# Linear attention layers: the two batch rows half a layer apart, each engine with an operation order of its own

## What was changed

A step `i` is now one batch row of one layer (`i // 2` the layer, `i % 2` the row), and there are 16 steps. TensorE's program for one step holds the attention part of one row and the MLP of the other row, a few operations of each in turn; the other engines have orders of their own, unrolled, with no hardware loop. Within a step, the two groups `j` of a row stand about half a step apart. Every layer's weights go to one of two buffers. The PSUM banks are shared out anew: q in one bank, k and v in two, the MLP's first product in two instead of four. ScalarE now writes both q + bias + 1 and its exponential straight from PSUM (VectorE wrote the first before), the small bias sums move to GpSimd, and one addition of the final step moves from VectorE to GpSimd. Both layernorms are still applied by VectorE. The final layernorm of row 0 is done while row 1 is still in its last MLP. The arithmetic is otherwise the same.

```diff
-    Wq, Wkv, Wo = sb("Wq", [P, P]), sb("Wkv", [P, 2 * P]), sb("Wo", [P, P])
-    W1, W2 = sb("W1", [P, 512]), sb("W2", [P, 4, D])
-    colA, colB = sb("colA", [P, 3]), sb("colB", [P, 6])
-    rowA, rowB = sb("rowA", [P, 5, P]), sb("rowB", [P, 3, P])
+    Wq, Wkv, Wo = sb("Wq", [P, 2, P]), sb("Wkv", [P, 2, 2 * P]), sb("Wo", [P, 2, P])
+    W1, W2 = sb("W1", [P, 2, 512]), sb("W2", [P, 2, 4, D])
+    colA, colB = sb("colA", [P, 2, 3]), sb("colB", [P, 2, 6])
+    rowA, rowB = sb("rowA", [P, 2, 5, P]), sb("rowB", [P, 2, 3, P])
     rowF = sb("rowF", [P, 4, P])
-    bq1, bk1 = sb("bq1", [P, 1]), sb("bk1", [P, 2, P])
-    sumA, sumB = sb("sumA", [P, P]), sb("sumB", [P, P])
+    bq1 = sb("bq1", [P, 2, 1])
+    sumA, sumB = sb("sumA", [P, 2, P]), sb("sumB", [P, 2, P])
...
+    def where(i, j):
+
+        return i // 2, 2 * (i % 2) + j, 2 * i + j
+
+    def live(i):
+        return 0 <= i < LAST
+
+    def cols(g):
+        return slice(g * 512, (g + 1) * 512)
+
+    def pair(k):
+
+        return ps[:, 1 + k, 0:2 * (P + HL1)].rearrange("p (t n) -> p t n", t=2)
 
     def kslice(g):
...
+            ln_rstd(c, e, ln0, 0)
+            ln_rstd(c, e, ln0, 1)
+            for i in range(LAST + 3):
+                attention_rstd(i - 3, 1)
+                attention_base(i - 2, 1)
+                mlp_base(i - 3, 1)
+                mlp_rstd(i - 3, 0)
+                attention_rstd(i - 2, 0)
+                prepare_a(i)
+                attention_base(i - 1, 0)
+                mlp_rstd(i - 3, 1)
+                prepare_b(i - 2)
+                mlp_base(i - 2, 0)
+                if i == 0:
+                    ln_rstd(c, e, ln0, 2)
+                    ln_rstd(c, e, ln0, 3)
+                if i % 4 == 3 and i // 4 < NG:
+                    shift_rows(i // 4)
...
-                biases(0)
-                biases(1)
-                phi_q(l, 0)
-                phi_k(l, 0)
-                phi_q(l, 1)
-                phi_k(l, 1)
-                biases(2)
-                phi_q(l, 2)
-                phi_k(l, 2)
-                biases(3)
-                states(0)
-                phi_q(l, 3)
-                phi_k(l, 3)
-                divide(0)
-                states(1)
-                divide(1)
-                divide(2)
-                add1(e, l, 0)
-                ln_stats(c, e, lna, 0, l)
-                divide(3)
-                for g in range(1, NG):
-                    ln_apply(c, e, lna, g - 1, l)
-                    add1(e, l, g)
-                    ln_stats(c, e, lna, g, l)
-                ln_apply(c, e, lna, NG - 1, l)
-                for g in range(NG):
-                    e.wait_ge(mlp["down"], l * NG + g + 1)
-                    e.wait_ge(s["base2"], l * NG + g + 1)
-                    e.tensor_tensor(grp(base, g), grp(base, g), bank4(c, 4 + g % 2), ALU.add).then_inc(mlp["out"], 1)
-                    e.wait_ge(mlp["out"], l * NG + g + 3)
-                    ln_stats(c, e, lnb, g, l)
-                    if g:
-                        ln_apply(c, e, lnb, g - 1, l)
-                ln_apply(c, e, lnb, NG - 1, l)
...
+            for i in range(LAST + 3):
+                mlp_norm(i - 3, 1)
+                kv_bias(i - 1, 0, 1)
+                attention_sum(i - 2, 1)
+                attention_stats(i - 2, 1)
+                kv_bias(i - 1, 1, 0)
+                kv_bias(i - 1, 1, 1)
+                attention_norm(i - 2, 1)
+                phi_k(i - 1, 0)
+                phi_k(i - 1, 1)
+                phi_q(i - 1, 0)
+                mask_state(i - 1)
+                if i == 1:
+                    ln_stats(c, e, ln0, 2)
+                    ln_stats(c, e, ln0, 3)
+                divide(i - 1, 0)
+                phi_q(i - 1, 1)
+                if i == 1:
+                    ln_apply(c, e, ln0, 2)
+                    ln_apply(c, e, ln0, 3)
+                mlp_sum(i - 2, 0)
+                mlp_stats(i - 2, 0)
+                attention_sum(i - 1, 0)
+                mlp_norm(i - 2, 0)
+                attention_stats(i - 1, 0)
+                divide(i - 1, 1)
+                attention_norm(i - 1, 0)
+                mlp_sum(i - 2, 1)
+                mlp_stats(i - 2, 1)
+                kv_bias(i, 0, 0)
...
+            def up(i, j, f):
+                if not live(i):
+                    return
+                l, g, n = where(i, j)
+                weights_b(e, l)
+                e.wait_ge(s["h1T"], n + 1)
+                if f >= 2:
+                    e.wait_ge(s["act"], 4 * n + f - 1)
+                elif f:
+                    wait(e, "y2", n if j else 2 * i)
+                else:
+                    wait(e, "act", 4 * n)
+                e.matmul(ps[:, 4 + (f + j) % 2, :], W1[:, l % 2, f * P:(f + 1) * P], h1T[:, cols(g)], start=True, stop=True)\
+                    .then_inc(s["up"], 1)
...
-                turn(0)
-                turn(1)
-                qkv(0)
-                turn(2)
-                qkv(1)
-                turn(3)
-                qkv(2)
-                qkv(3)
-                state(0)
-                attend(0)
-                attend(1)
-                state(1)
-                turn_att(0)
-                attend(2)
-                project(0)
-                turn_att(1)
-                attend(3)
-                project(1)
-                turn_att(2)
-                project(2)
-                turn_att(3)
-                turn2(0)
-                e.wait_ge(s["wB"], l * 64 + 64)
-                up(0)
-                turn2(1)
-                project(3)
-                up(1)
-                turn2(2)
-                down(0)
-                turn2(3)
-                up(2)
-                down(1)
-                up(3)
-                down(2)
-                down(3)
...
+            for i in range(LAST + 2):
+                project(i - 1, 0)
+                up(i - 2, 1, 2)
+                up(i - 2, 1, 3)
+                attend(i - 1, 1)
+                turn(i, 0)
+                down(i - 2, 1)
+                queries(i, 0)
+                turn_att(i - 1, 1)
+                turn2(i - 1, 0)
+                keys_values(i, 0, 0)
+                keys_values(i, 0, 1)
+                up(i - 1, 0, 0)
+                project(i - 1, 1)
+                turn(i, 1)
+                up(i - 1, 0, 1)
+                keys_values(i, 1, 0)
+                keys_values(i, 1, 1)
+                up(i - 1, 0, 2)
+                queries(i, 1)
+                up(i - 1, 0, 3)
+                state(i)
+                turn2(i - 1, 1)
+                attend(i, 0)
+                down(i - 1, 0)
+                turn_att(i, 0)
+                up(i - 1, 1, 0)
+                up(i - 1, 1, 1)
...
+            def query(i, j):
+                if not live(i):
+                    return
+                l, g, n = where(i, j)
+                e.wait_ge(s["q"], n + 1)
+                e.wait_ge(s["bq1"], l + 1)
+                wait(e, "qf", n - 1)
+                e.activation(q1[:, j, :], ps[:, 0, :], ACT.Identity, bias=bq1[:, l % 2, :]).then_inc(s["q1"], 1)
+
+            def exp_query(i, j):
+                if not live(i):
+                    return
+                l, g, n = where(i, j)
+                e.wait_ge(s["q"], n + 1)
+                wait(e, "qf", n - 1)
+                e.activation(qe[:, j, :], ps[:, 0, :], ACT.Exp, bias=colA[:, l % 2, 2:3]).then_inc(s["qe"], 1)
...
+            for i in range(LAST + 2):
+                gelu(i - 2, 0, 0)
+                query(i - 1, 0)
+                take(i - 1, 1)
+                gelu(i - 2, 0, 1)
+                exp_key(i - 1, 0)
+                exp_query(i - 1, 0)
+                exp_key(i - 1, 1)
+                exp_query(i - 1, 1)
+                gelu(i - 2, 0, 2)
+                gelu(i - 2, 0, 3)
+                query(i - 1, 1)
+                take2(i - 2, 1)
+                take_att(i - 1, 0)
+                gelu(i - 2, 1, 0)
+                gelu(i - 2, 1, 1)
+                gelu(i - 2, 1, 2)
+                gelu(i - 2, 1, 3)
+                take(i, 0)
+                take_att(i - 1, 1)
+                take2(i - 1, 0)
```

More of the change, by code:

```diff
@@ L2098, in _ @@
         def _(e):
[L2099 to L2112, removed]
@@ new lines, in prepare_a @@
+            def prepare_a(i):
+                l, k = i // 2, i // 2 % 2
+                if not live(i) or i % 2:
+                    return
+                weights_a(e, l)
+                e.tensor_scalar(rowA[:, k, 3, :], rowA[:, k, 3, :], 1.0, None, ALU.add).then_inc(s["bk1"], 1)
+                e.tensor_scalar(bq1[:, k, :], colA[:, k, 2:3], 1.0, None, ALU.add).then_inc(s["bq1"], 1)
+                e.tensor_tensor(sumA[:, k, :], rowA[:, k, 1, :], rowA[:, k, 2, :], ALU.add).then_inc(s["sumA"], 1)
@@ new lines, in prepare_b, with attention_rstd, mlp_rstd @@
+            def prepare_b(i):
+                l, k = i // 2, i // 2 % 2
+                if not live(i) or i % 2:
+                    return
+                weights_b(e, l)
```

(246 more changed lines are left out.)

284 lines of the change are left out of this document (82 added, 202 removed), and 4 rows, old and new, of the table s.

## The program it belongs to

```python
q = _phi((h @ wq + bq_).reshape(b, s, H, DH))        # _phi(t) = elu(t) + 1, H = 16, DH = 8
k = _phi((h @ wk + bk_).reshape(b, s, H, DH))
v = (h @ wv + bv_).reshape(b, s, H, DH)
kv = jnp.einsum('bshd,bshm->bhdm', k, v)
z = 1.0 / (jnp.einsum('bshd,bhd->bsh', q, k.sum(axis=1)) + 1e-06)
att = jnp.einsum('bshd,bhdm,bsh->bshm', q, kv, z).reshape(b, s, d)
h = h + att @ wo + bo_
h = _ln(h, g1_, be1_)
y = jax.nn.gelu(h @ w1 + c1_, approximate=False) @ w2 + c2_
return (_ln(h + y, g2_, be2_), None)
```

## Baseline

| | |
|---|---|
| time, median of 3 | 2474.89 us (2473.68 to 2476.4) |
| the profiled execution | 2476.87 us, span 2475.0 us |
| TensorE / VectorE / ScalarE / GpSimd busy, whole span | 85% / 70% / 49% / 23% |
| this stage in the trace | from about 1257 us to 1865 us |
| TensorE / VectorE / ScalarE / GpSimd busy, 1250 to 1862 us | 489.36 / 452.46 / 215.76 / 249.05 us |

### Its profile

How to read it: one execution, slowest core, us unless ns; L and a number is a source line. 1 busy time by engine, 2 the same in 40 slices (tenths; PEclk the granted TensorE clock), 3 DMA queues, 4 the chain that set the end, 5 groups by cost and what they waited for, 6 DMA issues and landing times. The chain is left out here.

```text
span 2475.0 us, 42442 instructions
## 1 busy us (share of the span) xinstructions
PE 2092.6 (85%) x15601; PEld 1277.7 (52%) x15601; DVE 1740.0 (70%) x4100; ACT 1216.3 (49%) x2044; POOL 569.4 (23%) x438
## 2 busy tenths in 40 slices
PE   4999999998699999999978888888864678888756
PEld 2677777777444454454446666666643411111344
DVE  5677777775556555655577777777778789999667
ACT  2555455552354445444424334333323389999633
POOL 2323333332300100100024443434431200000221
PEclk9899999999899999999989999999986889999978
DMA  1000000000145434435410000000000040100000
GB/s 61 12 12 12 12 7 12 12 12 7 31 122 146 135 94 122 115 96 143 136 49 22 21 21 10 21 16 17 21 0 0 22 170 18 35 18 18 20 0 18
DMA packets 95704, 112.24 MB, mean 45 GB/s; under 512 B 30460, under 2 KB 69172, under 8 KB 95540
## 3 DMA queue, kind: packets, MB, share of 16 engines
q1 hardware_dynamic: 86323, 109.77, 15.7%
q10 hardware_dynamic: 9216, 0.27, 0.2%
HBM read 99.50 MB, written 10.49 MB: 44 GB/s over the span
## 5 line engine op out<-in xcount | busy, mean ns | idle before, releaser
L2637 DVE TENSOR_REDUCE qc_mx<-ps 128x1 f32<-128x1024 f32 x256 | 298.7, 1215 | 17.7 <-PE ps L2653 17.6
L2612 ACT ACTIVATE qc_E<-ps,qc_mx 128x1024 f32<-128x1024 f32 x256 | 284.7, 1114 | 28.1 <-DVE qc_mx L2637 27.9
L1247 DVE TENSOR_TENSOR mx_sg<-mx_sg,mx_us 128x512 f32<-128x512 f32 x192 | 134.3, 700 | 226.0 <-ACT mx_us L1633 225.7
L1629 ACT ACTIVATE mx_sg<-ps 128x512 f32<-128x512 f32 x192 | 114.6, 597 | 209.0 <-PE ps L1401 208.9
L2653 PE MATMUL ps<-qa_qs,qa_ks 64*128 64x512 bf16 x512 | 155.7, 392 | 54.4 <-ACT qc_E L2612 44.9
L1401 PE MATMUL ps<-mx_zT,mx_w 128*128 128x512 f32 x384 | 197.9, 597 | 2.5 <-DMA mx_w<-in_moe_w 2.5
L1404 PE MATMUL ps<-mx_zT,mx_w 128*128 128x512 f32 x384 | 197.0, 595 | 0.0
L1414 PE MATMUL ps<-mx_sg,mx_w 128*128 128x512 f32 x384 | 195.1, 594 | 1.5 <-DMA mx_w<-in_moe_w 1.3
L2662 PE MATMUL ps<-qc_E,qc_vz 128*32 128x512 f32 x1024 | 140.6, 623 | 5.7 <-DVE qc_vz L2631 2.9
L2653 PEld LDWEIGHTS ps<-qa_qs,qa_ks 64*128 64x128 bf16 x512 | 28.0, 94 | 227.0 <-ACT qc_E L2612 211.4
L1633 ACT ACTIVATE mx_us<-ps 128x512 f32<-128x512 f32 x192 | 114.6, 597 | 50.1 <-PE ps L1404 50.0
(11 more groups left out here) (422 smaller groups left out, 4525.6 us busy)
## 6 DMA issues: line engine op xcount, KB each, us to landing
mx_cb<-mx_rows SPq DMA_DIRECT2D x64, 384.0 KB, 3.5
mx_cb<-mx_rows SPq DMA_DIRECT2D x64, 256.0 KB, 4.0
mx_w<-in_moe_w SPq DMA_DIRECT2D x96, 128.0 KB, 2.1
mx_cb<-mx_rows SPq DMA_DIRECT2D x64, 128.0 KB, 3.7
mx_w<-in_moe_w SPq DMA_DIRECT2D x96, 64.0 KB, 3.6
gdn_Ab<-gdn_blocks SPq DMA_DIRECT2D x16, 256.0 KB, 3.2
la_W<-in_la_W SPq DMA_DIRECT2D x16, 256.0 KB, 2.9
qa_qs<-qk_rows SPq DMA_DIRECT2D x8, 512.0 KB, 4.0
```

Of the source, the lines that this page charges most:

```text
L1247: e.tensor_tensor(sg[:, r, :], sg[:, r, :], us[:, r, :], ALU.mult).then_inc(s["au"], 1)
L2612: e.activation(E[:, t % 3, h, :], slot(u), ACT.Exp, bias=mx[:, u % 8:u % 8 + 1], accum_out=zs[:, u % 8:u % 8 + 1]).then_inc(s["drained"], 1)
L2637: e.tensor_reduce(mx[:, u % 8:u % 8 + 1], slot(u), AX, ALU.max, negate=True).then_inc(s["mx"], 1)
```

## On the chip

The kernel now needs 0.8% less time.

| | before | after |
|---|---|---|
| time, median of 5 | 2476.4 us (2473.68 to 2481.16) | 2456.2 us (2454.0 to 2463.27) |
| span of the profiled execution | 2475.0 us | 2457.9 us (an execution of 2460.02 us) |
| first transpose of the stage to its last addition | 1267.5 to 1864.8, 597 us | 1264.9 to 1847.9, 583 us |

The ratio is 0.992, with a 95% interval of 0.9899 to 0.9942: faster by 20 us, half of what was forecast. The stage itself is 14 us shorter in the two profiled executions, where 40 were forecast, and it starts 2.6 us earlier, where perhaps 2 were.

The account below looks back on a forecast made before the run. TensorE's work bounds a step: 31.1 us plus 1.7 idle; fifteen steps 492 us, two ends about 24 each, layernorm 17, sum 557 against 597: 40 less, perhaps 2 more from starting earlier. Predicted 2433 us, between 2410 and 2460.

Parts of the forecast that it names:

- The waits that the stagger removes: Linear attention stage: TensorE's 19.6 us before k and v products, VectorE's 47.6 us in the MLP, would face other work.
- q's bias: Attention part: VectorE loses the q bias, four times 0.745 us per layer, and ScalarE takes it.
- The floor of 31.1 us of TensorE work per step: Full step of the linear attention stage: at least 31.1 us, half of TensorE's 62.2 us busy per layer.
- The 1.7 us of idle per step: Full step: 1.7 us allowed for waits a fixed order keeps (state, division, 1/sigma), giving 32.8 us against 36.5.
- The 15 steps: Full steps of the linear attention stage, 32.8 us each, 492 us in all.
- The final layernorm after the last MLP normalisation: End of the stage: 17 us instead of 24, with row 0's part done earlier.
- The two parts that run alone: First attention part and last MLP part, bound by their own chains, about 24 us each.
- The strongest way to the other side: Four engines' in-order programs lock, a step takes 36.5 us again, kernel about 2489 us; chance of slower 0.11.
- ScalarE's table loads: Linear attention stage: ScalarE takes some more table loads and has room, being busy 27.5 of 73 us per layer.

## Looking back

### Why the prediction missed the size

The direction was right, the size was not: 42 us were forecast and 20 came. The main cause of what was measured is that staggering the rows removes TensorE's old waits and gives about half of the gain back where VectorE's normalisation and GpSimd's residual base operations run at the same time. Two added waits that keep GpSimd's pairs off most of the normalisations, with all work kept, took the changed kernel from 2456 to 2412 us, 64 below the kernel before. With the base operations cut to 8 of 128 columns in both kernels, the change was worth 45 us (2433 to 2388); with them whole, 20. That the 45 lies near the forecast of 42 is luck: both kernels are then others than those that the forecast was made for.

**The waits that the stagger removes.** The prediction said that TensorE's wait for VectorE before the k and v products, and VectorE's for TensorE in the MLP, would face work of the other kind. Right. Over the whole stage the first fell from 27.5 us to under 2, the second from 76.7 to 23.8. The reason given for the first, that VectorE is the limit of the attention part, was only a part of it: with small base operations in the kernel before this wait was 6.9 us, so the old kernel already paid for meetings there. The stagger freed k's activation (busy 34.0 us before, 20.6 after) and held the normalisations more (108.4 us before, 149.8 after; 72.0 in the kernel before with small base operations). So VectorE, which was to be relieved of q's bias, about 1.5 us a step, stayed busy for 26.6 us a step, against 26.5 before.

**The floor of 31.1 us of TensorE work per step.** It was half of the busy time in 73 us, and a layer took 71.7, not 73, with 30.4 us of TensorE work per half at a mean granted clock of 0.93. In the 14 full steps of the changed kernel it is busy for 29.5 us a step, at 0.97. The floor was too high by 1.6 us: 0.7 from the 73 us, and most of the rest because it took the old clock along. With small base operations the kernel before, its orders unchanged, had 28.9 us per half layer at 0.99, and the changed kernel 28.1 at 1.00. This hid a part of the other error.

**The 1.7 us of idle per step.** This is the term that was mis-sized. A full step has 33.82 - 29.46 = 4.4 us of idle. The prediction listed the waits of a fixed order (state, division, 1/sigma) and put nothing down for VectorE's operations getting longer. But the stagger puts the normalisation of one group beside GpSimd's base operations of another in every step. Four normalising operations that take 1.1 us alone then take up to 3.4, and TensorE waits for their results for 46.6 us in the stage (2.9 before). Without the 6.0 us at the first transpose and the 4.2 in the last part this is 2.4 us a step, more than half of the idle; after such a wait TensorE also runs for some microseconds below its full clock. With the base operations made small, a full step takes 29.3 us and TensorE is busy for 28.1, which is 1.1 us of idle: the 1.7 would have been enough in a kernel without the meetings. The sign was in the profile before: a mean of 451 to 520 ns for an operation whose median is 341, with single ones at 1316.

**The rest of the sum.** The 15 steps came to 507 us instead of 492. The final layernorm after the last MLP normalisation took 15.4 us, from 1832.5 to 1847.9; 17 were forecast. The two parts that run alone took the remaining 60 us (75.6 outside the steps, less 15.4) instead of 48. These 12 us are nearly half of the stage's excess of 26. In the last part, too, a normalisation was held (3.14 us for four), and TensorE waited 4.2 us for the next; how much of the 12 the meetings make was not tried.

**The strongest way to the other side** was said to be four in-order programs that lock into each other, with VectorE's list of small operations gaining waits of 1 to 2 us. The list did grow, but the orders alone were not the cause: with the same orders and small base operations the step fell by 4.2 us, and with one wait added by 2.0. Orders matter through what they put side by side. With one GpSimd pair moved a place later the aimed-at wait fell from 2.4 to 0.4 us, and the kernel rose to 2495 us, because two pairs then stood beside the attention normalisation and k's activation.

**ScalarE's table loads** were set aside as harmless. Their number doubled, 32 against 16 of 1.28 us, and without them (gelu in place of exp) the kernel took 2468 us, not less than 2456: they did not hold the step. Why it was slower stays open. What the remaining meetings cost, in the attention normalisation of group 1 and in the mask's second operation, was not tried by itself; the kernel with small base operations is 24 us below the one with two waits, and that difference holds GpSimd's shorter work too.

### What to carry to other kernels

When a schedule is made denser, list for each VectorE operation between SBUF tiles which GpSimd operation can now run beside it, and price it at the end of that operation, not at its own duration. The old kernel may have such meetings too, as here, and a change moves them as well as making new ones. An operation's minimum, median and maximum in the old trace tell whether it is of the kind that is held. A wait that costs an idle engine about 1 us can free a busy one from 2. Here this gained 31 us, while a new order, which moved the meeting to another place, lost 39.

### What the runs showed of the hardware

- VectorE's operations between SBUF tiles are held while a GpSimd operation runs: the normalising `tensor_scalar` of 0.34 us took up to 1.44 us, the `scalar_tensor_tensor` with two SBUF inputs (k's activation) a mean of 1.18 us in the kernel with the moved pair, against 0.68 in the changed kernel. In the kernels before and after, the addition of k's and v's bias, with an input in PSUM, kept its mean (0.684 and 0.690 us), and so did the statistics (0.28 us). It goes both ways: the GpSimd multiplication of 1.27 us took 2.86 when a VectorE operation with two SBUF inputs had begun 0.16 us earlier.
- The Trainium skill, on the page "SBUF — State Buffer" under "Who interferes with whom", says that VectorE and GpSimd share a port pair which is an exclusive lock for a whole instruction, taken by `tensor_scalar` in a two-port mode, and that an operation with two SBUF inputs contends with GpSimd's reads. The durations here agree with it: 0.34 us against up to 1.44 for the `tensor_scalar`, 0.68 against 1.18 for the operation with two SBUF inputs, and 0.684 and 0.690 where one input lies in PSUM.
- In the kernel before, making GpSimd's base operations small took 52 us off VectorE's held operations (36 from the normalisations, 12 from k's activation, 4.5 from q's) and 43 us off the kernel. TensorE's granted clock between 1300 and 1700 us rose from 0.94 to 0.99.
- A wait of TensorE of 2.4 us was followed by 5 us at a mean granted clock of 0.66, and eight products took 2.91 us instead of 1.89. In the kernels with the added waits the clock was 1.00 between 1300 and 1700 us.
